# Splitting the source rows inside the first dense range of a layer, and pausing after every gather: one change to a three-layer relational graph convolution

## The chip, the cores and the metric

The kernel runs on one core of one Trainium2 chip. The metric is the device time of one execution in microseconds (us). Engines are named as the profile names them: PE is the matrix engine and PEld its weight loads, DVE the vector engine, ACT the scalar engine, POOL the GpSimd engine, SP the sync engine, which only issues DMAs here.

## The reference

There are 6250 nodes with 128 features and 100000 edges, sorted by destination, with one of four relations each. The destinations are drawn as the square of a uniform number, so low nodes get many edges and high nodes few. Three layers run one after the other:

```python
def _rgcn_conv(x, edge_index, edge_type, W, root, bias):
    src, dst = (edge_index[0], edge_index[1])
    x_src = x[src]
    out = x @ root + bias
    for r in range(N_REL):
        mask = (edge_type == r).astype(x.dtype)
        s = jax.ops.segment_sum(x_src * mask[:, None], dst, num_segments=N_NODES)
        c = jax.ops.segment_sum(mask, dst, num_segments=N_NODES)
        mean = s / jnp.maximum(c, 1.0)[:, None]
        out = out + mean @ W[r]
    return out
for l in range(N_LAYERS - 1):
    x = jax.nn.relu(_rgcn_conv(x, edge_index, edge_type, weights[l], roots[l], biases[l]))
x = _rgcn_conv(x, edge_index, edge_type, weights[-1], roots[-1], biases[-1])
result = layernorm(x_initial + x)
```

## The kernel before, in words

Nodes lie in 49 blocks of 128, edges in 196 groups of 512, each of four tiles of 128 edges. Each layer splits its edges in two.

- **Sparse groups (items `S`).** For each tile POOL issues one indirect DMA (`gather`, L740) that fetches 128 rows of the table `ytab` (each node's row times each relation's weights) into one slot of `ring`, which holds nine groups. DVE builds a selection matrix `S` for the tile (L1370), and PE multiplies the two into a partial sum (L909), one group of four tiles to one item. Layer 0 has 138 such groups, layers 1 and 2 have 119 each, the last of them with two tiles: 474 gathers a layer. After gathers POOL clears a small tile `pause` (`rest`, L730): in layers 0 and 1 once behind each gather, in layer 2 four times behind each group's four gathers. Gather `n` waits until PE has done group `n - 9`.
- **Dense ranges (items `C`).** The most crowded edges lie in up to nine ranges. For each range a matrix of counts, 128 destinations by all sources, is multiplied with the source rows themselves: 25 pieces `C` to a range, two blocks of 128 sources to a piece, two matmuls of 512 columns to a block (L993), because the source rows are held in `xs` as a high and a low part. Layer 0 builds and uses five ranges, layer 1 loads those five from `a_dram` and builds four more, layer 2 loads all nine. ACT turns a loaded piece into fp32 (`turn`, L1069, from `aring`, which holds two chunks of two pieces each). `P`, `N`, `M`, `F` and `G` prepare a range and close it.
- **Row items (`X`).** There are 13 of them in a layer, four blocks each: SP loads the rows from `hrows` into `xst` (`x_load`, two buffers), ACT writes the high part (L1076) and DVE the low part (L1515). An `X` of layer l waits until every dense matmul of layer l-1 is done (`s_dn`).
- **Ends of blocks (`E`, in the last layer `L`).** When all sums of a block have been added (items `A`, DVE L1392), DVE applies relu (L1510), PE multiplies with the next layer's weights (L785 to L791), ACT evacuates (L1022 to L1027), and SP stores the new `ytab` and `hrows` rows. The blocks that dense ranges feed (0 to 4 in layer 0, 0 to 8 in layer 1) come late, after the last `G`. The first gather of a layer waits for all stores of the layer before (`y_stored`).

The planner `schedule` writes one list of items per layer; PE, ACT, DVE and SP each walk it in order, POOL walks the gathers on its own. The planner reckons with costs of its own (`GATHER`, 1.25 to a tile in layers 1 and 2), and in those layers spreads the dense items by due times, so that they end `ENDING` before the gathers do:

```python
pace = max(1.0, (sum(ntile) * gather - ENDING) / sum(max(cost(li, it)) for it in dense)) if li else 1.0
```

With `ENDING` at 50 the dense items of a later layer are spread over 592.5 - 50 = 542.5 of the planner's units, and its list places the last dense piece of layer 1 behind `S111` and that of layer 2 behind `S105`.

The row items of layers 1 and 2 stand outside the dense list. In the lists of before the end of layer 0 reads `F4 X1.2 X1.3 X1.4 X1.5 G4 E29 S104 ... E31 X1.6 E0 E1 E2 E3 E4 ... E43 X1.9 ... E47 X1.10 E48 X1.11 X1.12`, and layer 1 begins `X1.1 X1.0 C0.0 C0.1`. The end of layer 1 reads `F8 X2.3 X2.4 X2.5 X2.6 X2.7 X2.8 E40 S112 ... E43 X2.9 E0 ... E8 S117 S118 ... E47 X2.10 E48 X2.11 X2.12`, and layer 2 begins `X2.2 X2.1 X2.0 C0.0`.

Of the kernel before, what the change touches and what calls it, by code (L numbers as in the profile page):

```python
# [20 lines left out]
NL = 3  # L21
# [5 lines left out]
SPAN = 116  # L27
START_PE, START_POOL = 205.0, 95.0
BANK = 4
LAG, ENDING, BEHIND, SPREAD, TURN = 12.0, 50.0, 20.0, 10.0, 6.0  # L30
CH, PIECE, TAHEAD = 4, 2, 3
GATHER = 1.36, 1.25

# [76 lines left out]
def schedule(pl, R):  # L110
# [22 lines left out]
            return m * 0.44, 0.0, 0.4 * m  # L133
        return {"N": (0.0, 2.0, 0.0), "M": (0.5, 0.0, 0.6), "F": (0.0, 0.7, 0.0), "G": (0.9, 0.6, 0.0)}[it[0]]

    split = []
    for li in range(NL):
        W, KH, sparse = pl.W[li], pl.KH[li], pl.sparse[li]
        NS = len(sparse)
        ntile = [min(4, pl.NT - 4 * g) for g in sparse]  # L140
        gather = GATHER[li > 0]
        start = START_PE if li == 0 else 0.0
        pe = dve = act = start
        pool = START_POOL if li == 0 else 0.0
        arrive, eaten, items = [], [], []
        rows = [("X", li, b) for b in reversed(range(NX)) if b not in split]
        if li:
            items += rows
        rows = [b for b in range(-(-KH // 4), NX)] if li < NL - 1 else []
        split = []  # L150
        dense = []
        bins = lambda w: [("P", w, g) for g in range(pl.win[w][0], pl.win[w][1])]
        xs = [("X", li, b) for b in range(NX)]
        if 0 in pl.built[li]:
            for n, it in enumerate(bins(0)):
                dense.append(it)
                if n % 2 and xs:
                    dense.append(xs.pop(0))
            dense += xs + [("N", 0)]
        for w in range(W):  # L160
            nxt = bins(w + 1) if w + 1 in pl.built[li] else []
            many = len(nxt)
            for k in range(NPC):
                dense.append(("C", w, k))
                if k == 6 and w:
                    dense.append(("G", w - 1))
                while nxt and (many - len(nxt)) * (NPC - 6) < many * (k + 1):
                    dense.append(nxt.pop(0))
                if k == NPC - 4:
                    dense.append(("M", w))  # L170
                    if w + 1 in pl.built[li]:
                        dense.append(("N", w + 1))
            dense.append(("F", w))
        dense.append(("G", W - 1))
        pace = max(1.0, (sum(ntile) * gather - ENDING) / sum(max(cost(li, it)) for it in dense)) if li else 1.0
        due = start
        done, late = KH, list(range(KH))
        batch, batches, added = [], [], [0, 0]
        log = [(-1e9, 0)]

        def summed(it):

            nonlocal batch
            if not batch and len(batches) > 1:
                flush()
            items.append(it)
            batch.append((it, pe))
            if len(batch) == BANK:
                batches.append(batch)
                batch = []  # L190

        def flush():
            b = batches.pop(0)
            items.append(("A", tuple(it for it, _ in b)))
            for it, _ in b:
                added[it[0] == "G"] += 1
            log.append((pe, added[0]))

        def step_pool():
            nonlocal pool  # L200
            n = len(arrive)
            if n >= NS or (n >= R and n - R >= len(eaten)):
                return False
            pool = max(pool, eaten[n - R] if n >= R else 0.0) + ntile[n] * gather
            arrive.append(pool + land)
            return True

        while True:
            while pool <= pe + 2 and step_pool():
                pass  # L210
            while batches and batches[0][-1][1] + LAG < pe:
                flush()
            if len(eaten) == NS and not dense:
                if batch:
                    batches.append(batch)
                    batch = []
                while batches:
                    flush()
            n = len(eaten)
            free = batch or len(batches) < 2  # L220
            m = added[0] if n == NS and not dense else max(c for t, c in log if t <= pe - SPREAD)
            full = pl.NB if m == NS else min(pl.need[sparse[m - 1]], pl.NB) if m > 1 else 0
            nx = dense[0] if dense else None
            x_done = not any(it[0] == "X" for it in dense)
            if rows and len(dense) < 2 and min(4 * rows[0] + 8, pl.NB) <= done:
                split.append(rows.pop(0))
                items.append(("X", li + 1, split[-1]))
            elif free and n < len(arrive) and arrive[n] <= pe:
                dve = max(dve, pe - 6) + 0.26 * ntile[n] + 0.35
                pe = max(pe, dve - 4) + 0.22 * ntile[n] + 0.1  # L230
                eaten.append(pe + 0.3)
                summed(("S", n))
            elif x_done and li < NL - 1 and done < full:
                items.append(("E", done))
                done += 1
                pe += 1.4
                act = max(act, pe) + 1.4
            elif li == NL - 1 and x_done and done < full and (full - done >= 4 or full == pl.NB):
                take = min(4, full - done)
                items.append(("L", tuple(range(done, done + take))))  # L240
                done += take
                pe += 0.9
            elif late and added[1] == W and full >= KH:
                if li < NL - 1:
                    items += [("E", k) for k in late]
                    pe += 1.4 * len(late)
                else:
                    items += [("L", tuple(late[a:a + 4])) for a in range(0, len(late), 4)]
                    pe += 0.25 * len(late)
                late = []  # L250
            elif nx and (free or nx[0] != "G") and (n == NS or nx[0] == "X" or due <= pe):
                dense.pop(0)
                if nx[0] == "G":
                    summed(nx)
                else:
                    items.append(nx)
                if nx[0] == "F" and nx[1] + 1 < W and not pl.second[li][nx[1]] and not pl.second[li][nx[1] + 1]:
                    due = max(due, pe + (TURN if li else TURN / 2))
                p, d, a = cost(li, nx)
                due = max(due + pace * max(p, d, a), pe - BEHIND)  # L260
                dve, act = max(dve, pe - 4) + d, max(act, pe - 4) + a
                pe = max(pe + p, dve - 1, act - 1)
            elif n < NS or dense:
                if not free:
                    pe = batches[0][-1][1] + LAG + 0.1
                elif n < len(arrive) and arrive[n] > pe:
                    pe = min(arrive[n], max(due, pe + 0.1)) if nx else arrive[n]
                elif not step_pool():
                    assert nx
                    pe = due  # L270
            elif late or done < pl.NB:
                raise AssertionError
            else:
                break

        layers.append(items)
# [3 lines left out]
def rgcn_kernel(nc, x, src, dst, typ, weights, roots, biases, c_ident, c_iota, c_tri, c_col, c_need,  # L280
                c_most, c_iota16, out):
    N, E = x.shape[0], src.shape[0]
    pl = Plan(N, E)
# [105 lines left out]
    with ctx:  # L389
# [240 lines left out]
        def sp_fast(e):  # L630
# [25 lines left out]
            for li, items in enumerate(layers):  # L656
                order = [(w, k) for w in range(pl.W[li]) if w not in pl.built[li] for k in range(NCH)]
                if li:

                    before = chunk_no[li, 0, 0]  # L660
                    for s in range(AS):
                        e.wait_ge(s_as[s], 16 * len(range(s, before, AS)))
                    for w, k in order[0:AS]:
                        load_chunk(li, w, k)
                    order, loaded = order[AS:], AS
                zb = 0

                def z_load(b):
# [10 lines left out]
                for it in items:  # L679
                    if it[0] == "X":  # L680
                        n = x_no[it]
                        if it[1]:
                            x_load(n)
                        elif n + XS < NX:
                            x_load(n + XS)
                    elif it[0] == "C":
                        _, w, p = it
# [45 lines left out]
        def gather(e, n):  # L733
# [3 lines left out]
            for i, t in enumerate(tiles[g]):  # L737
# [2 lines left out]
                e.indirect_dma_start(ring[0:m, at:at + P], None, Y[li % 2],  # L740
                                     bass.IndirectOffsetOnAxis(ap=idxc[0:m, t:t + 1], axis=0)
                                     ).then_inc(s_ring[n % R], 16)
                if li < NL - 1:
                    rest(e)
            if li == NL - 1:
                for i in range(4):
                    rest(e)

        def gpsimd_engine(e):
            tail = FULL // 32 * 32  # L750
# [217 lines left out]
        def pe_chunk(e, li, it):  # L968
# [6 lines left out]
            if kc == 0:  # L975
# [1 line left out]

                last = [v for v in range(w) if pl.second[li][v] == pl.second[li][w]]
                e.wait_ge(q["s_fd"], f_no[li, ("F", last[-1])] + 1 if last else wbase[li])
                if li:  # L980
                    e.wait_ge(q["s_xw"], NX * (li + 1))
            if f == 0:
                e.wait_ge(q["s_xw"], ks[-1] // 4 + 1)
            built = w in pl.built[li]
            bank = banks_of(li, w)

# [734 lines left out]
```

## Time and profile before

| | |
|---|---|
| median of 3 runs | 2609.86 us (2605.98 to 2610.18) |
| the profiled execution's own time | 2602.84 us |
| its span, first to last instruction | 2601.0 us |
| busy: POOL / PE / DVE / ACT | 1888.5 / 1717.0 / 1250.5 / 1009.5 us |
| TensorE clock granted, mean | 0.798 of full speed |

Times in the rows are counted from the start of the span. A row of instructions ends with the idle time of its engine just before it and what ended that idle time; "issue" is time in which the engine waited for nothing that the profile shows.

### The profile page before, as it was taken

How to read it: one execution, taken by the hardware profiler on the slowest of the kernel's cores; microseconds unless marked ns; L12 is line 12 of the kernel's file. 1: busy time of each engine (PE TensorE's matmuls, PEld its weight loads, DVE VectorE, ACT ScalarE, POOL GpSimd, SP SyncE). 2: the span in 40 equal slices, each digit the busy share in tenths (PEclk: the TensorE clock that was granted, in tenths of full speed). 3: DMA queues.
4: the chain of work that ended last, by engine and by line, in shares of the span. 5: the costliest groups of instructions: out<-in, count | busy, mean ns of one | idle time of the engine just before them, and what ended most of it. 6: DMA issues, size and time to landing. Idle time of an engine off the chain costs nothing.

```text
span 2601.0 us, 29065 instructions
## 1 busy us (share of the span) xinstructions
PE 1717.0 (66%) x7831; PEld 1208.1 (46%) x7831; DVE 1250.5 (48%) x4096; ACT 1009.5 (39%) x1499; POOL 1888.5 (73%) x3006
## 2 busy tenths in 40 slices
PE   7415665788888644468886776766476667766663
PEld 4203332455555433346664454544265555555552
DVE  4988884988775423212255464544132133222223
ACT  4200011455677510336545454555353333333310
POOL 0475998887887688287888888874177777777775
PEclk9756575998998876679889787888788888788875
DMA  6201222333444432347643333433454444454422
GB/s 202 102 19 38 63 67 72 101 115 107 139 148 138 141 96 74 116 140 207 188 134 119 107 125 112 137 122 125 141 176 135 126 144 146 139 148 139 139 81 64
DMA packets 164859, 314.38 MB, mean 121 GB/s; under 512 B 34816, under 2 KB 85120, under 8 KB 164692
## 3 DMA queue, kind: packets, MB, share of 16 engines
q1 hardware_dynamic: 113096, 210.74, 24.0%
q0 software_dynamic: 47936, 98.12, 14.5%
q10 hardware_dynamic: 3660, 3.60, 0.5%
q8 instruction: 67, 1.10, 0.2%
q14 instruction: 100, 0.82, 0.1%
HBM read 206.52 MB, written 105.80 MB: 120 GB/s over the span
## 4 chain that ended last, share of the span: by engine, by line
PE 28%; POOL 24%; issue 16%; DVE 15%; another core or an unknown queue 6%; ACT 5%; DMA 4%; DVEq 1%; ACTq 1%; SPq 0%; POOLq 0%
POOL ring L740 20%; PE psD L993 8%; POOL pause L730 5%; PE psGR L909 3%; PE psT L1009 3%; PE psRB L909 3%; PE psT L785 2%; DVE S L1370 2%; ACT afull L1093 2%; PE psY L785 2%; DMA xst<-hrows 2%; DVE V L1421 2%; PE psY L1009 1%; DMA aring<-a_dram 1%
## 5 line engine op out<-in xcount | busy, mean ns | idle before, releaser
L740 POOL DMA_INDIRECT ring<-ytab,idxc x1498 | 1522.2, 1016 | 671.3 <-issue 286.4
L993 PE MATMUL psD<-afull,xs 128*128 128x512 f32 (+1 forms) x1666 | 629.2, 504 | 173.4 <-issue 78.3
L1370 DVE TENSOR_SCALAR S<-iota,relc,wc 128x128 f32<-128x128 f32 x1498 | 424.2, 368 | 265.1 <-remote 92.6
L993 PEld LDWEIGHTS psD<-afull,xs 128*128 128x128 f32 (+1 forms) x1666 | 355.4, 225 | 275.3 <-issue 156.9
L1069 ACT ACTIVATE afull<-aring 128x1024 fp32r<-128x1024 f16 (+1 forms) x350 | 344.6, 1033 | 329.3 <-DMA aring<-a_dram 80.8
L730 POOL MEMSET pause<- 1x160 int32 x1500 | 366.9, 245 | 20.8
L909 PE MATMUL psGR<-S,ring 128*128 128x128 f32 x1480 | 253.0, 326 | 163.0 <-DMA ring<-ytab,idxc 123.7
L909 PE MATMUL psRB<-S,ring 128*128 128x128 f32 x1516 | 248.5, 316 | 149.3 <-DMA ring<-ytab,idxc 131.8
L909 PEld LDWEIGHTS psGR<-S,ring 128*128 128x128 f32 x1480 | 234.2, 235 | 194.1 <-issue 166.3
L909 PEld LDWEIGHTS psRB<-S,ring 128*128 128x128 f32 x1516 | 230.8, 226 | 180.4 <-issue 132.3
L1420 DVE TENSOR_SCALAR V<-iota,recs 128x128 f16<-128x128 f16 x588 | 162.6, 277 | 264.1 <-remote 108.1
L1093 ACT ACTIVATE afull<-psT 128x512 fp32r<-128x512 f32 x295 | 171.0, 593 | 214.5 <-remote 105.2
L1097 ACT ACTIVATE aring<-afull 128x1024 f16<-128x1024 f32 (+1 forms) x225 | 234.1, 1040 | 21.0 <-ACT afull L1093 0.4
L1421 DVE TENSOR_SCALAR V<-iota,recs 128x512 f16<-128x512 f16 x588 | 212.3, 361 | 0.0
L993 PE MATMUL psB<-afull,xs 128*128 128x512 f32 (+1 forms) x588 | 181.1, 457 | 8.2 <-issue 4.9
L1009 PE MATMUL psT<-V 128*128 128x512 f16 x390 | 151.5, 425 | 21.3 <-issue 13.9
L1076 ACT ACTIVATE xs<-xst 128x512 fp32r<-128x512 f32 (+1 forms) x39 | 23.6, 605 | 332.0 <-DMA xst<-in_x 251.1
L993 PEld LDWEIGHTS psB<-afull,xs 128*128 128x128 f32 (+1 forms) x588 | 123.7, 223 | 38.6 <-issue 7.7
L785 PE MATMUL psT<-wt,node 128*128 128x512 f32 (+1 forms) x134 | 90.7, 766 | 74.3 <-DVE node L1510 54.6
L785 PE MATMUL psY<-wt,node 128*128 128x512 f32 (+1 forms) x160 | 95.5, 682 | 64.2 <-DVE node L1510 42.5
L1392 DVE TENSOR_TENSOR node<-node,psRB 128x128 f32 x199 | 57.1, 287 | 157.6 <-issue 76.3
L1093 ACT ACTIVATE afull<-psY 128x512 fp32r<-128x512 f32 x146 | 86.4, 592 | 87.0 <-remote 43.1
(198 smaller groups left out, 1516.7 us busy)
## 6 DMA issues: line engine op xcount, KB each, us to landing
aring<-a_dram SPq DMA_DIRECT2D x168, 512.0 KB
a_dram<-aring SPq DMA_DIRECT2D x108, 512.0 KB
ytab<-yst SPq DMA_DIRECT2D x144, 256.0 KB
ring<-ytab,idxc POOLq DMA_INDIRECT x1498
hrows<-yst SPq DMA_DIRECT2D x96, 64.0 KB
xst<-hrows SPq DMA_DIRECT2D x24, 256.0 KB
xst<-in_x SPq DMA_DIRECT2D x12, 256.0 KB
yst<-in_x SPq DMA_DIRECT2D x11, 256.0 KB
```

Source lines behind the costliest of these rows:

```text
L730: e.memset(pause[:], 0).then_inc(q["s_rest"], 1)
L740: e.indirect_dma_start(ring[0:m, at:at + P], None, Y[li % 2], bass.IndirectOffsetOnAxis(ap=idxc[0:m, t:t + 1], axis=0)).then_inc(s_ring[n ...
L785: e.matmul(y_bank(li, k)[0:bw[k], :], h, wt[:, li].rearrange("i r o -> i (r o)"), start=True, stop=True).then_inc(q["s_ym"], 1)
L909: last = e.matmul(o, ring[0:m, at:at + P], S[0:m, n % NS, i, :], start=(i == 0), stop=(i == len(tiles[g]) - 1))
L993: last = e.matmul(bank[:], xs[0:m, s, i, :], a, start=(i == 0 and s == 0), stop=(i == NB - 1 and s == 1))
L1009: e.matmul(tbank(u)[:], ohs[:, v % NO, :], ohk[:, v % NO, :], start=(j == 0), stop=(j == c - 1)).then_inc(q["s_bd"], 1)
L1069: e.activation(afull[:, n % AF, 0:m, :], aring[:, cc % AS, o:o + m, :], ACT.Copy).then_inc(q["s_cv"], 1)
L1093: e.activation(afull[:, n % AF, j, :], tbank(u)[:], ACT.Copy).then_inc(q["s_tA"], 1)
L1097: e.activation(aring[:, cc % AS, half:half + m, :], afull[:, n % AF, 0:m, :], ACT.Copy).then_inc(q["s_cv"], 1)
L1370: last = e.tensor_scalar(S[:, n % NS, i, :], iota[:], relc[:, t:t + 1], wc[:, t:t + 1], ALU.is_equal, ALU.mult)
L1420: e.tensor_scalar(ohs[:, v % NO, :], iota16[:, 0:P], recs[:, 0, at:at + 1], None, ALU.is_equal)
L1421: e.tensor_scalar(ohk[:, v % NO, :], iota16[:], recs[:, 1, at:at + 1], None, ALU.is_equal).then_inc(q["s_oh"], 1)
```

## The change

The row items of layers 1 and 2 leave the ends of the layers. They are put into the first dense range of their own layer, one ahead of every second piece, in rising order of blocks; a piece then waits only for the rows that it reads, and SP loads the first two sets of rows at the layer's start, each later one when the item two before it comes up. The late blocks of a layer are closed one by one, with other items allowed between them, not in one run. `ENDING` goes from 50 to 100, so the dense items of the two later layers are spread over 492.5 units where they had 542.5. In the last layer `rest` stands behind every gather, as in the other layers. The code of the loads and waits is brought into line with that.

```diff
-LAG, ENDING, BEHIND, SPREAD, TURN = 12.0, 50.0, 20.0, 10.0, 6.0
+LAG, ENDING, BEHIND, SPREAD, TURN = 12.0, 100.0, 20.0, 10.0, 6.0
...
-    split = []
...
-        rows = [("X", li, b) for b in reversed(range(NX)) if b not in split]
-        if li:
-            items += rows
-        rows = [b for b in range(-(-KH // 4), NX)] if li < NL - 1 else []
-        split = []
...
             for k in range(NPC):
+                if li and w == 0 and k % 2 == 0:
+                    dense.append(("X", li, k // 2))
                 dense.append(("C", w, k))
...
-            if rows and len(dense) < 2 and min(4 * rows[0] + 8, pl.NB) <= done:
-                split.append(rows.pop(0))
-                items.append(("X", li + 1, split[-1]))
-            elif free and n < len(arrive) and arrive[n] <= pe:
+            if free and n < len(arrive) and arrive[n] <= pe:
...
             elif late and added[1] == W and full >= KH:
                 if li < NL - 1:
-                    items += [("E", k) for k in late]
-                    pe += 1.4 * len(late)
+                    items.append(("E", late.pop(0)))
+                    pe += 1.4
+                    act = max(act, pe) + 1.4
                 else:
...
-                late = []
-            elif nx and (free or nx[0] != "G") and (n == NS or nx[0] == "X" or due <= pe):
+                    late = []
+            elif nx and (free or nx[0] != "G") and (n == NS or (nx[0] == "X" and not li) or due <= pe):
...
                     order, loaded = order[AS:], AS
+                    for n in range(NX * li, NX * li + min(XS, NX)):
+                        x_load(n)
...
                     if it[0] == "X":
                         n = x_no[it]
-                        if it[1]:
-                            x_load(n)
-                        elif n + XS < NX:
+                        if n % NX + XS < NX:
                             x_load(n + XS)
...
-                if li < NL - 1:
-                    rest(e)
-            if li == NL - 1:
-                for i in range(4):
-                    rest(e)
+                rest(e)
...
-                if li:
-                    e.wait_ge(q["s_xw"], NX * (li + 1))
-            if f == 0:
-                e.wait_ge(q["s_xw"], ks[-1] // 4 + 1)
+            if w == 0:
+                e.wait_ge(q["s_xw"], NX * li + ks[-1] // 4 + 1)
```

## Rows read from the trace of the kernel before

**Rows 1.** The page, part 1: busy us, share of the span, instructions.
```profile
PE 1717.0 (66%) x7831; PEld 1208.1 (46%) x7831; DVE 1250.5 (48%) x4096; ACT 1009.5 (39%) x1499; POOL 1888.5 (73%) x3006
```
**Rows 2.** Stretches: busy of PE, PEld, DVE, ACT, POOL; clock, DMA share, GB/s.
```profile
881.00:1086.90 205.90, 94.02 (x403) 67.17 (x402) 56.49 (x208) 33.34 (x85) 120.16 (x202) 0.70 0.30 88
...
1096.30:1795.90 699.60, 525.73 (x2417) 373.51 (x2417) 305.28 (x1123) 367.58 (x522) 566.19 (x934) 0.85 0.45 140
1795.90:1872.30 76.40, 37.82 (x151) 22.40 (x150) 18.70 (x65) 24.11 (x62) 0.02 (x1) 0.73 0.35 114
...
1872.30:2578.00 705.70, 457.80 (x2003) 370.43 (x2003) 201.24 (x745) 233.05 (x251) 556.14 (x944) 0.79 0.46 136
```
**Rows 3.** Timeline of POOL in layer 2: first group, one amid, last group.
```profile
1872.28 0.96 POOL L740 DMA_INDIRECT ring<-ytab,idxc  x1 [83.34 <-DMA hrows<-yst]
...
2202.49 0.95 POOL L740 DMA_INDIRECT ring<-ytab,idxc  x1 [0.17 <-issue]
...
2207.18 1.06 POOL L730 MEMSET pause<- 1x160 int32 x4
2208.41 0.95 POOL L740 DMA_INDIRECT ring<-ytab,idxc  x1 [0.17 <-issue]
...
2578.02 0.95 POOL L740 DMA_INDIRECT ring<-ytab,idxc  x1 [0.17 <-issue]
```
**Rows 4.** Timeline of POOL early in layer 1, two groups' first gathers.
```profile
1103.30 0.95 POOL L740 DMA_INDIRECT ring<-ytab,idxc  x1 [0.16 <-issue]
...
1108.64 0.95 POOL L740 DMA_INDIRECT ring<-ytab,idxc  x1 [0.16 <-issue]
```
**Rows 5.** POOL by line, 1086.9 to 1140, then 1144 to 1790: busy, mean ns, idle.
```profile
L740 POOL DMA_INDIRECT ring<-ytab,idxc x40 | 38.3, 958 | 53.1 <-DMA hrows<-yst 46.8 <-issue 6.3
L730 POOL MEMSET pause<- 1x160 int32 x39 | 8.8, 226 | 0.0
...
L740 POOL DMA_INDIRECT ring<-ytab,idxc x434 | 422.1, 972 | 121.0 <-issue 66.7 <-remote 39.3 <-PE psGR L909 8.1
L730 POOL MEMSET pause<- 1x160 int32 x434 | 106.3, 245 | 0.2
```
**Rows 6.** Waits of PE in layer 2: us in total, times, longest.
```profile
PE psRB L909 <- DMA ring<-ytab,idxc: 111.4, 43, 6.0
PE psGR L909 <- DMA ring<-ytab,idxc: 105.3, 44, 5.7
```
**Rows 7.** Timeline of PE around the row items of layers 1 and 2.
```profile
895.40 2.07 PE L785 MATMUL psY<-wt,node 128*128 128x512 f32 x2 [11.49 <-DVE node L1510]
...
1062.12 2.08 PE L785 MATMUL psT<-wt,node 128*128 128x512 f32 x2 [9.83 <-DVE node L1510]
...
1075.44 2.04 PE L785 MATMUL psY<-wt,node 128*106 128x512 f32 x2 [5.69 <-DVE node L1510]
...
1096.33 1.19 PE L993 MATMUL psD<-afull,xs 128*128 128x512 f32 x2 [18.25 <-ACT afull L1069]
...
1810.86 2.07 PE L785 MATMUL psY<-wt,node 128*128 128x512 f32 x2 [14.96 <-DVE node L1510]
...
1829.00 2.07 PE L785 MATMUL psT<-wt,node 128*128 128x512 f32 x2 [5.77 <-DVE node L1510]
...
1860.69 2.04 PE L785 MATMUL psT<-wt,node 128*106 128x512 f32 x2 [5.92 <-DVE node L1510]
```
**Rows 8.** Timeline of POOL at the end of layer 0 and the start of layer 1.
```profile
900.10 1.03 POOL L740 DMA_INDIRECT ring<-ytab,idxc  x1 [16.15 <-PE psRB L909]
...
1086.94 0.96 POOL L740 DMA_INDIRECT ring<-ytab,idxc  x1 [46.79 <-DMA hrows<-yst]
```
**Rows 9.** A row item's price: ACT timeline, the chain's slowest load, the busiest DMA stretch.
```profile
1799.48 0.63 ACT L1076 ACTIVATE xs<-xst 128x512 fp32r<-128x512 f32 x1 [3.64 <-DMA xst<-hrows]
...
1079.07 7.91 DMA xst<-hrows
...
1170.00:1235.00 65.00, 55.89 (x273) 43.37 (x272) 16.24 (x57) 40.55 (x42) 50.78 (x86) 0.97 0.71 208
```

## The prediction

> **What bounds the kernel now.** I read the busy shares first. POOL is the busiest engine, at 73% [rows 1], which is not yet a bound; so I asked for the stretches between the first gather of one layer and that of the next, and then for what each engine waited for in them.
>
> Three stretches behave differently. In layer 2, from the first gather at 1872.28 to the last group's at 2578.02, there are 118 steps of a group in 705.7 us, 5.98 us each, and one step amid them, 2202.49 to 2208.41, takes 5.92 with nothing but issue in between [rows 3]. PE meanwhile waits 111.4 + 105.3 = 216.7 us for gathered rows [rows 6]. Layer 2 is bound by POOL's own instructions.
>
> In layer 1 the same 434 gathers and single pauses fill the 646 us from 1144 to 1790, 1.49 us each or 5.95 to a group, but 39.3 + 8.1 us of that are waits that end with PE or with something that the profile can't name [rows 5]; early in the layer, where nothing holds POOL, a group takes 1108.64 - 1103.30 = 5.34 us [rows 4]. So here POOL could go faster, and is held by the nine slots of the ring, which PE frees in its own order. PE issues for 525.7 of 699.6 us in this stretch [rows 2], the rest being short waits on ACT and DVE in an order that can't be left.
>
> The third kind is the end of a layer. POOL is idle for 46.79 us ahead of layer 1 [rows 8] and for 83.34 ahead of layer 2 [rows 3]. PE works for 37.8 of the 76.4 us between the last dense matmul of layer 1 and the first gather of layer 2 [rows 2]. It waits there for DVE, and what stands ahead of DVE's relu in the order is a row item: 14.96 us behind `X2.3` to `X2.8`, 5.77 behind `X2.9`, 5.92 behind `X2.10`; in layer 0 it is 11.49 behind `X1.2` to `X1.5`, 9.83 behind `X1.9`, 5.69 behind `X1.10` [rows 7].
>
> **The change part by part.**
>
> *Pauses in layer 2.* No instruction is added or taken; four pauses in a row become one behind each gather. The row costs 1.06 us, and each gather that follows another directly waits 0.30 more to issue, which makes 5.92 [rows 3]. With single pauses a group takes 5.34 undisturbed [rows 4]. Over longer stretches of the same pattern it is 4 x (0.958 + 0.226 + 6.3/40) = 5.37, and in the thick of layer 1, waits on others left out, 4 x (0.972 + 0.245 + 66.7/434) = 5.48 [rows 5]. These are the bounds. DVE is busy for 44% of that thick part and for 29% of layer 2 [rows 2]; I take 5.44. The gain is 118 x (5.98 - 5.44) = 64 us, between 59 and 76, if PE keeps up. PE's own work in layer 2 is about 705.7 - 216.7 = 489 us, 4.1 us to a group; with the dense items pulled into the first 96 groups, where they were in the first 106, it is some 4.6, still under 5.44, and nine slots of ring level it. If that cover is gone, POOL runs at layer 1's 5.95 and the gain is 4 us.
>
> On the pauses a rule speaks against the change. The gather and the pause are both longer where DVE is busier: 958 to 972 ns, and 226 to 245 ns [rows 5]. The Trainium skill (SBUF — State Buffer, Who interferes with whom) says that a DVE instruction in a two-port mode keeps the port pair that it shares with GpSimd for its whole length, and that the other engine then fully blocks. By that rule four separate pauses meet such holds more often than four in a row; at layer 1's rate the sum for the pauses would be 59 us where I take 64.
>
> *Row items out of the end of layer 0.* The three waits above, 11.49 + 9.83 + 5.69 = 27 us, go. The first also holds a group back, and POOL's 16.15 us wait at 900.10 with it [rows 8], so the gain could be 16.15 + 9.83 + 5.69 = 32; if the tail is set by PE's other work, it is the last two alone, 15.5. I take 27.
>
> *Row items out of the end of layer 1.* 14.96 + 5.77 + 5.92 = 27 us [rows 7], at least the first 15. Layer 1 also begins sooner: its first dense matmul starts at 1096.33, 9.4 us behind the first gather [rows 7, 8], since the chunk loads stand behind all 13 row loads in SP's queue. Now chunks and two row loads go out first, on rows stored long before; I take 6 of the 9.4. In layer 2 the same is worth nothing, for POOL is the bound there.
>
> *Row items in the first dense range.* 13 loads of 256 KB, 13 splits on ACT at 0.63 us [rows 9] and as many on DVE now stand among 25 pieces. In layer 2 PE's waits for gathers cover them; without that cover they would cost what they cost layer 1. There the busiest stretch already moves 208 GB/s at a DMA share of 0.71 [rows 9]; a row load on top of each 512 KB chunk makes 768 KB of 512. The 3.3 MB at 208 GB/s are 16 us, the upper bound; hidden they are 0. I take 8, since the share would come near one. Behind a late `X` stand, on PE, its two pieces and then the next group, whose slot POOL needs.
>
> *Late blocks one by one.* 9 blocks in layer 1, 5 in layer 0: the same instructions, in a stretch where gathers come every 5.34 us or more. 0 if hidden; 9 x 2.08 us, a first matmul at the lower clock [rows 7], or 19, if each stands alone. I take 4.
>
> *`ENDING`.* 50 units at 5 to a group let the dense items end ten groups sooner. In layer 1 PE's list holds the same work in another order: 0. The 47 us of POOL's waits there [rows 5] bound it; half of them either way, 24.
>
> Sum: layer 0 -27; layer 1 -27 - 6 + 8 + 4 = -21; layer 2 -64; together -112 us. Of the profiled execution's 2602.84 that leaves 2491; that execution lay 7 us under the median of the runs shown, by which it would be 2498. I give 2494.
>
> **The rivals.**
>
> *PE takes POOL's place in layer 2.* For it: in layer 1 POOL is held at 5.95 with PE issuing 75% of the time, and in the shortened layer 2 PE would issue 458 of 642 us, 71%, more while the dense items last. Against it: layer 2 has no `E`, and its groups never wait for a slot now. Layer 2 gains 4, not 64: 2554.
>
> *The first range of layer 1 is bound by loads.* For it: share 0.71 before any row load [rows 9], ACT's in-order queue, where a row item stands behind conversions that wait for the next chunk. Against it: row loads are asked for two items ahead. If the 13 pairs take 3 us more each and the late blocks their full 19, layer 1 ends 40 us longer in place of 21 shorter: 2555. The Trainium skill (DMA: Bandwidth & Descriptors, Issuing engines are not separate DMA queues) has it that DMAs of all issuing engines run on the same 16 engines and interleave, so gathers would be slowed along with chunks.
>
> *More is freed than I count.* With the dense items over sooner the ring empties, and POOL's 47 us of waits in layer 1 go as well: 2449.
>
> *Slower.* One mechanism: SP walks one list, and each row load waits there for the item two before it, behind a chunk load that waits for ACT. If no trip overlaps another, a pair of pieces waits for a load and both splits. A load in a busy stretch took 7.91 us [rows 9], about 9.2 with the splits; a pair now takes about 2.9 (273 matmuls in 65 us, 12 to a pair with its share of groups) [rows 9]. That costs 13 x 6.3 = 82 us in layer 1 in place of the 8 counted, still less than the 112 + 8 = 120 that it would have to eat up. From 12.1 us to a pair it decides, 13 x (12.1 - 2.9) = 120; at 13 it would be 131 in place of 8, 2494 + 123 = 2617. The two loads in flight speak against it.
>
> **How the numbers follow.** The forecast has 0.56, with its own range of 2465 to 2525; PE as the bound 0.16, loads 0.11, more freed 0.10, slower 0.05; 0.02 is left for sums that cancel. The range takes in the first three and the upper half of the fourth: 2446 to 2558. A measurement tells this kernel from no change at about 0.2%, 5 us; by the same cases faster has 0.93, same 0.02, slower 0.05.
>
> **What would show it.** Steps of 5.4 us between groups in layer 2, pauses one at a time, and PE still waiting for gathered rows, though less than 217 us. POOL's idle time ahead of layer 1 near 30 us and ahead of layer 2 well under 60. No relu that waits behind a row split at a layer's end. In the first ranges, little waiting of PE for ACT or of ACT for `xst`. It would be wrong if groups in layer 2 wait for slots, if a gather grows well past 0.97 us there, or if the first range of layer 1 stretches by tens of us.

## The result and the profile after

| | before | after |
|---|---|---|
| median, 8 runs each | 2610.11 us (2602.65 to 2617.53) | 2521.41 us (2507.77 to 2529.59) |
| ratio to before | 1 | 0.966, 95% interval 0.9637 to 0.9682 |
| profiled execution, its span | 2602.84, 2601.0 us | 2526.44, 2524.6 us |
| first gather of layer 1 | 1086.94 us | 1062.16 us |
| first gather of layer 2 | 1872.28 us | 1803.93 us |
| last group's first gather | 2578.02 us | 2489.12 us |

The kernel is 89 us faster; 112 were forecast. The first gathers cut the span into layers. Up to layer 1's the changed kernel saves 24.8 us. Layer 1 takes 741.8 where it took 785.3, 43.6 less by the unrounded rows. Layer 2 takes 720.7 to the end where it took 728.7, 8.0 less. Together 76.4, the difference of the spans; the profiled executions lie 7 us under their median before and 5 over it after, hence 76 here and 89 above.

The stretches of the changed kernel, in the columns of [rows 2]: layer 1 from its first gather to its last group's, from there to layer 2's first gather, and layer 2 to its last group's:

```profile
1062.20:1772.80 710.60, 528.21 (x2472) 372.36 (x2472) 317.70 (x1158) 384.49 (x563) 573.48 (x945) 0.86 0.47 146
1772.80:1803.90 31.10, 18.43 (x95) 12.04 (x95) 8.42 (x36) 9.57 (x28) 2.36 (x4) 0.87 0.47 155
1803.90:2489.10 685.20, 451.35 (x1977) 357.16 (x1977) 195.72 (x717) 237.36 (x258) 559.53 (x944) 0.76 0.48 141
```

The timeline of POOL, the rows that answer to [rows 3, 8]:

```profile
1062.16 0.96 POOL L734 DMA_INDIRECT ring<-ytab,idxc  x1 [30.24 <-DMA hrows<-yst]
...
1772.79 1.01 POOL L734 DMA_INDIRECT ring<-ytab,idxc  x1 [0.16 <-issue]
...
1803.93 0.96 POOL L734 DMA_INDIRECT ring<-ytab,idxc  x1 [28.61 <-DMA hrows<-yst]
...
2489.12 0.95 POOL L734 DMA_INDIRECT ring<-ytab,idxc  x1 [0.16 <-issue]
```

POOL's idle time ahead of layer 1 falls from 46.79 us to 30.24 and ahead of layer 2 from 83.34 to 28.61. Inside layer 1 nothing is won: the groups take 710.6 us where they took 699.5, 11 us more. All of that layer's gain lies behind its last group's first gather, 31.1 us where it was 85.9.

Layer 2 is the surprise. Its 118 steps take 685.2 us, 5.81 each, where 5.44 was forecast. POOL by line in layer 2, and PE's longest waits there, in the columns of [rows 5] and [rows 6]:

```profile
L734 POOL DMA_INDIRECT ring<-ytab,idxc x472 | 451.8, 957 | 154.0 <-issue 73.7 <-remote 46.1 <-DMA hrows<-yst 28.6
L724 POOL MEMSET pause<- 1x160 int32 x472 | 109.1, 231 | 0.1
```

```profile
PE psGR L899 <- issue: 49.9, 59, 1.8
PE psD L981 <- issue: 47.0, 31, 9.1
PE psRB L899 <- issue: 37.9, 43, 4.3
PE psB L981 <- issue: 35.7, 26, 10.1
PE psD L981 <- ACT afull L1057: 20.0, 2, 13.6
```

The 217 us in which PE waited for gathered rows [rows 6] are gone from the list. In their place stand 49.9 + 47.0 + 37.9 + 35.7 = 170.5 us of idle time for which the profile finds no cause. That can also be a wait whose signal the trace lacks: of the 7584 signals of landing that the code asks for in layer 2 (16 to each of 474 gathers) the trace of before holds 4040, this one 1472. POOL now waits 46.1 us for what the profile can't name, as it did in layer 1 [rows 5]: the ring is full. Behind the last group's first gather 35.5 us are left where 23.0 were, since the groups that lie in the ring are still to be summed; that gives back 12.5 of the 20.5 us won before.

### The profile page after: what moved, and what is told of

Same layout as the page of the kernel before. It is cut to its first block, busy times and chain, and to the rows that moved or that the text cites. A ratio compares the mean times of both kernels' runs of the same rounds, so it can differ in the third digit from the quotient of the medians.

```text
span 2524.6 us, 29108 instructions
## 1 busy us (share of the span) xinstructions
PE 1688.3 (67%) x7831; PEld 1188.1 (47%) x7831; DVE 1248.5 (49%) x4096; ACT 1007.9 (40%) x1499; POOL 1893.1 (75%) x3004
## 4 chain that ended last, share of the span: by engine, by line
PE 38%; issue 20%; DVE 13%; another core or an unknown queue 11%; POOL 7%; ACT 6%; DMA 3%; DVEq 1%; ACTq 1%; SPq 0%; POOLq 0%
PE psD L981 11%; POOL ring L734 6%; PE psB L981 5%; PE psGR L899 4%; PE psRB L899 4%; PE psT L997 3%; DVE S L1358 3%; DMA aring<-a_dram 3%; PE psY L775 2%; ACT afull L1081 2%; ACT afull L1057 2%; PE psT L775 2%; PE psY L997 1%; DVE V L1409 1%
## 5 line engine op out<-in xcount | busy, mean ns | idle before, releaser
L981 PE MATMUL psD<-afull,xs 128*128 128x512 f32 (+1 forms) x1666 | 615.8, 493 | 232.8 <-issue 130.0
L981 PEld LDWEIGHTS psD<-afull,xs 128*128 128x128 f32 (+1 forms) x1666 | 342.4, 216 | 341.9 <-issue 201.5
L899 PEld LDWEIGHTS psGR<-S,ring 128*128 128x128 f32 x1480 | 240.5, 234 | 117.5 <-issue 93.2
L1503 DVE TENSOR_TENSOR xs<-xst,xs 128x512 fp32r<-128x512 f32 (+1 forms) x39 | 25.6, 658 | 180.0 <-ACT xs L1064 102.3
L1380 DVE TENSOR_TENSOR node<-node,psRB 128x128 f32 x199 | 57.1, 287 | 114.4 <-issue 73.9
```

Source lines behind the costliest of these rows:

```text
L899: last = e.matmul(o, ring[0:m, at:at + P], S[0:m, n % NS, i, :], start=(i == 0), stop=(i == len(tiles[g]) - 1))
L981: last = e.matmul(bank[:], xs[0:m, s, i, :], a, start=(i == 0 and s == 0), stop=(i == NB - 1 and s == 1))
```

## The experiments

Runs of one group below were made on one chip and share its times of the kernel before; ratios of different groups can be compared only roughly, as run 5 shows. So most readings are by stage, from one profiled execution each. Stages of identical code differ between executions on one chip too: layer 0 by 7.8 us (runs 5 and 8), layer 1 by 4 to 5 (runs 5, 7 and 8; 9, 10 and 11).

**Parts undone or done alone (before on this chip 2594.82 us).**

*1. The pauses alone.* The kernel before, with `rest(e)` behind each gather in layer 2.

```diff
-                if li < NL - 1:
-                    rest(e)
-            if li == NL - 1:
-                for i in range(4):
-                    rest(e)
+                rest(e)
```

> The kernel before with one part of the change alone: in layer 2 a pause behind each gather instead of four behind a group. Theory A (PE takes POOL's place: the time saved on pauses comes back as waits for slots of the ring): groups of layer 2 step by 5.8 to 5.9 us, POOL waits for slots, the whole gains 8 to 20 us, 2590 to 2602. Theory B (the pauses are worth what was forecast, and in the changed kernel the row items and earlier dense items of layer 2 ate it): steps of 5.4 us with PE waiting for gathered rows, 2546.

2586.46 us, ratio 0.996 (0.9942 to 0.9978): 8.4 us. The groups of layer 2 take 680.4 us, 5.77 each, with POOL waiting again:

```profile
L740 POOL DMA_INDIRECT ring<-ytab,idxc x473 | 452.0, 956 | 208.6 <-DMA hrows<-yst 86.3 <-issue 72.3 <-remote 46.0
```

So neither the row items nor the earlier dense items ate the 59 to 76 us of the forecast; they were never there. The same row shows POOL idle for 86.3 us ahead of layer 2, which is the tail of layer 1 with nothing moved out of it.

*2. Four pauses in a row in the changed kernel* (the diff above, reversed).

> The changed kernel with this one part undone: four pauses behind a group in layer 2. Theory A (PE is the bound of layer 2 with single pauses): the groups step by 5.95 to 5.98 us, PE waits for gathered rows again, and the kernel is 8 to 21 us slower than the changed one, 2529 to 2542. Theory B (crowded layer 2): the crowding stays, the pauses come on top or hide behind it, 2521 to 2585, and the ring stays full.

2508.83 us, 0.9661 (0.9636 to 0.9687), under the range of both theories, whose times were reckoned from another chip; the stages decide. The ring is empty again, the groups step by 704.8 / 118 = 5.97 us, and PE waits 241 us for rows. Layer 2 takes 727.9 us to the end; in the two runs of the changed kernel on this chip with single pauses (3 and 4) it takes 717.0 and 715.3. So the pauses are worth 11 to 13 us. POOL's own price is (448.9 + 106.7 + 20.3 + 128.0) / 118 = 5.97 us a group, from its first two rows here; the other two are PE's waits:

```profile
L734 POOL DMA_INDIRECT ring<-ytab,idxc x472 | 448.9, 951 | 157.0 <-issue 128.0 <-DMA hrows<-yst 27.7 <-PE psGR L903 1.2
L724 POOL MEMSET pause<- 1x160 int32 x472 | 106.7, 226 | 20.3
```

```profile
PE psGR L903 <- DMA ring<-ytab,idxc: 126.1, 45, 4.8
PE psRB L903 <- DMA ring<-ytab,idxc: 115.0, 42, 4.9
```

Layer 2 of this kernel also has the row items in its first range. With 727.9 us against 728.7 before, on another chip, they cost nothing there that shows; nor do they under single pauses, 717.0 in run 3 against 715.6 in run 1, on this one.

*3. `ENDING` at 50 in the changed kernel.*

```diff
-LAG, ENDING, BEHIND, SPREAD, TURN = 12.0, 100.0, 20.0, 10.0, 6.0
+LAG, ENDING, BEHIND, SPREAD, TURN = 12.0, 50.0, 20.0, 10.0, 6.0
```

> The changed kernel with the old ENDING of 50. Theory A (ending the dense items sooner is what freed the extra 25 us at the end of layer 1): a sum of the last groups of layer 1 waits 45 us or more behind its rows' landing again, where it is 20 in the changed kernel, and the time is 2540 to 2550. Theory B (the extra comes with the single late blocks or the row items): 2515 to 2526.

2522.73 us, 0.9706 (0.9677 to 0.9735). POOL's idle time ahead of layer 2 is 50.3 us, where run 1 had 86.3 and run 2, with `ENDING` at 100, has 27.7:

```profile
L734 POOL DMA_INDIRECT ring<-ytab,idxc x21 | 20.2, 961 | 54.4 <-DMA hrows<-yst 50.3 <-issue 3.1 <-remote 1.0
```

The row items are worth 36 us of that idle time and `ENDING` 23. Over the whole of layer 1, on this chip: 788.6 us in run 1, 748.6 here, 732.2 in run 2. So 40.0 for the row items with the single late blocks, 16.4 for `ENDING`. The sums of layer 1's last nine groups start 31 us behind the end of their rows' packets, on average, not the 45 that was expected, and 21 in run 2: theory A has the direction, the size is smaller.

*4. The late blocks in one run.*

```diff
-                    items.append(("E", late.pop(0)))
-                    pe += 1.4
-                    act = max(act, pe) + 1.4
+                    items += [("E", k) for k in late]
+                    pe += 1.4 * len(late)
+                    late = []
```

> The changed kernel with the late blocks of dense ranges in one run again, as before. Theory A (they are worth nothing or up to 5 us by themselves): 2517 to 2526. Theory B (spreading them is what emptied the ring at the end of layer 1): 2540 to 2550, with POOL waiting for slots behind the run of blocks. If each late block stood alone as a cost, this run would be up to 19 us faster: 2502.

2494.79 us, 0.9609 (0.9577 to 0.9641), under all that was expected and 14 us under run 2, of which the pauses explain 11 to 13. The stages can't confirm that split: the profiled execution is the slowest of the six, 2513.06 us, and spans 2511.2 us where run 2's spans 2511.4. In it layer 2 takes 715.3 us where run 2 has 727.9, layer 1 takes 734.2 against 732.2, and layer 0 is 10.3 us longer. By its median the late blocks one by one gain nothing on this chip.

**What holds layer 2 (another chip, before 2596.98 us).**

*5. The changed kernel itself.*

> The changed kernel itself, unedited, beside the others of this call on one chip. Expected 0.966 of the kernel before, 0.9637 to 0.9682, and in the profile layer 2 again at 5.7 to 5.85 us a group with the ring full.

2489.0 us, 0.9584 (0.9556 to 0.9612): outside the interval of the first measurement. The same program gains 89 us on one chip and 108 on another. Layer 2's groups take 681.1 us, 5.77 each.

*6. Runs 2 and 4 together*, both diffs.

> The changed kernel with two parts undone: the late blocks in one run, and four pauses behind a group in layer 2. If the two add up (the run alone gave 0.961 of the kernel before, the four pauses 0.966, as the changed kernel), about 0.961. Theory A (layer 2 ends within 10 us of the same time whichever of POOL and PE holds it): 0.958 to 0.965, layer 2 at 5.97 us a group. Theory B (a ring that is full is by itself a loss): below 0.958.

2516.69 us, 0.9686 (0.9661 to 0.9711), 27.7 us slower than run 5 and outside both expectations. Layer 2 makes up 14.8 of it (726.4 against 711.6) and layer 1 another 14.2 (742.0 against 727.8). So here the run of late blocks costs 14 us, and in run 4 nothing: their worth, 0 to 14, is not settled.

*7. Pauses twice as long.*

```diff
-                rest(e)
+                rest(e, 320 if li == NL - 1 else PAUSE)
```

> The changed kernel with each pause of layer 2 twice as long, 320 elements, still one behind each gather, so that POOL needs some 6.0 us for a group as before the change. Theory A (PE's answers come late because PE is behind): PE waits for gathered rows, a group is summed 2 to 4 us after it lands, engines that wait for PE go on at once, and the time is that with four pauses, 0.966 to 0.970. Theory C (the pauses between gathers disturb PE): PE's answers stay 5 to 10 us late, and the time is above 0.972.

2503.57 us, 0.9643 (0.9619 to 0.9667), a little under theory A's range and 14.6 us slower than run 5. The groups take 698.2 us, 5.92 each, with a pause still behind each gather. PE's idle time without a cause is gone from the list, and PE waits for rows. POOL's two rows, then PE's longest waits:

```profile
L734 POOL DMA_INDIRECT ring<-ytab,idxc x472 | 451.7, 957 | 106.5 <-issue 76.2 <-DMA hrows<-yst 30.1 <-PE psRB L899 0.2
L724 POOL MEMSET pause<- 1x320 int32 x472 | 171.8, 364 | 0.0
```

```profile
PE psRB L899 <- DMA ring<-ytab,idxc: 115.2, 41, 4.6
PE psGR L899 <- DMA ring<-ytab,idxc: 100.9, 43, 4.8
PE psD L981 <- ACT afull L1057: 13.6, 1, 13.6
PE psRB L899 <- DVE S L1358: 9.4, 2, 5.1
```

POOL's own price is 4 x (0.957 + 0.364) + 76.2 / 118 = 5.93 us. So the place of the pauses between the gathers does PE no harm. A group every 5.92 us leaves PE 216 us to wait, and one every 5.38, which POOL could deliver, finds it late.

*8. Half of the dense matmuls left out in layer 2.*

```diff
-                for s in range(2):
+                parts = 2 if li < NL - 1 else 1
+                for s in range(parts):
...
```

> The changed kernel with the low half of the node rows left out of the dense matmuls of layer 2: 441 fewer matmuls there, some 100 us of PE by the records, and the same gathers, pauses, conversions and loads. Theory A (PE's own work is what holds layer 2 with single pauses): the groups step by 5.4 us, PE waits for gathered rows, layer 2 is 40 us shorter, the whole 2475 to 2490 on a chip where the changed kernel takes 2521. Theory B (loads, conversions or POOL itself hold it): steps stay at 5.75 or more.

2497.65 us, one run. The stretch of layer 2 has 1546 matmuls in place of 1977 and PE is busy for 365 us in place of 451, and the groups take 676.2 us, 5.73 each:

```profile
1788.40:2464.60 676.20, 365.26 (x1546) 285.80 (x1546) 197.72 (x717) 237.31 (x258) 560.27 (x945) 0.70 0.48 143
```

Theory A falls: with half of the dense work gone the step is 0.04 us shorter than in run 5, on the same chip.

**A floor, or a state that feeds itself (a third chip, before 2615.67 us).**

*9. Pauses of 240 elements* (as 7, with 240).

> The changed kernel with each pause of layer 2 at 240 elements, between the 160 of the change and the 320 of the run before, so that POOL alone would need about 5.65 us for a group. Theory A (PE cannot do a group of layer 2 in less than some 5.75 us): the ring fills as with 160, answers late by 5 us and more, steps 5.75. Theory D (PE can do it in less, and is slow only once it has fallen behind): PE waits for gathered rows, steps of 5.65, layer 2 some 10 to 15 us shorter than with 160 elements, and 30 shorter than with 320.

2531.06 us, 0.9671 (0.9633 to 0.971). POOL's own price is 4 x (0.957 + 0.300) + 73.9 / 118 = 5.65 us, and the groups take 688.9 us, 5.84 each, with POOL waiting, as by theory A:

```profile
L734 POOL DMA_INDIRECT ring<-ytab,idxc x473 | 452.7, 957 | 131.7 <-issue 73.9 <-DMA hrows<-yst 34.7 <-remote 21.8
L724 POOL MEMSET pause<- 1x240 int32 x472 | 141.5, 300 | 0.1
```

*10. Long pauses behind the first 24 groups alone.*

```diff
-                rest(e)
+                rest(e, 320 if li == NL - 1 and n < sbase[li] + 24 else PAUSE)
```

> The changed kernel with pauses of 320 elements behind the gathers of the first 24 groups of layer 2, where the dense items stand closest and the row items are, and 160 from there on. Theory D (PE is slow only once it is behind): after group 24 the steps are 5.4 us with PE waiting for rows, layer 2 takes 24 x 5.9 + 94 x 5.4 = 650 us to its last gather, 30 less than the changed kernel. Theory A (a floor of 5.75): the steps go to 5.4 for some ten groups until the ring is full, and to 5.75 from there; layer 2 takes 680 to 685.

2529.06 us, 0.9654 (0.9616 to 0.9692). For 24 groups PE is on time; the next ten steps take 5.35 us each, the one after them 9.39, with the ring full, and from there they average 5.84. The stretches of layer 2, in the columns of [rows 2]:

```profile
1812.00:1953.00 141.00, 92.32 (x404) 73.31 (x404) 39.71 (x127) 61.01 (x69) 125.74 (x190) 0.81 0.53 162
...
1965.00:2009.00 44.00, 17.47 (x66) 12.17 (x65) 2.33 (x8) 5.47 (x6) 38.65 (x67) 0.61 0.31 85
2009.00:2502.60 493.60, 339.98 (x1515) 275.04 (x1514) 155.70 (x594) 166.84 (x181) 398.35 (x672) 0.78 0.47 138
```

In the 44 us in which the ring fills PE is busy for 17.5, DVE for 2.3 and ACT for 5.5, and POOL gathers on. This is how PE falls behind. From 1973 to 2017 it starts weight loads and matmuls, singly or in pairs, only every 0.7 us or a multiple of that, and the eight matmuls of one group, between which the program waits for nothing, take 15 us. From the timeline of PE:

```profile
1992.29 0.37 PE L899 MATMUL psRB<-S,ring 128*128 128x128 f32 x1 [1.54 <-issue]
1994.39 0.37 PE L899 MATMUL psRB<-S,ring 128*128 128x128 f32 x1 [1.73 <-issue]
1995.80 0.37 PE L899 MATMUL psRB<-S,ring 128*128 128x128 f32 x1 [1.04 <-issue]
...
2007.02 0.37 PE L899 MATMUL psRB<-S,ring 128*128 128x128 f32 x1 [2.42 <-issue]
```

The granted clock does not start it: it is 1.00 from 1972.5 to 1975, when the starts are already that far apart, and 0.50 behind that. PE was on time before, so it is not late only because it was behind already, and it does not catch up afterwards: theory D falls.

*11. Chunk loads cut to a quarter in layer 2.*

```diff
-                e.dma_start(aring[:, cc % AS, 0:len(pl.chunks[k]), :], a_view(w, k))...
+                c = 1 if li == NL - 1 else len(pl.chunks[k])
+                e.dma_start(aring[:, cc % AS, 0:c, :], a_view(w, k)[:, 0:c])...
```

> The changed kernel with the chunk loads of layer 2 cut to their first block of four (128 KB in place of 512), the other three blocks of the chunk left as they lie: the same instructions, waits and gathers, a third of the chunk traffic. Theory B (the traffic of chunk loads beside gathers is what holds PE in layer 2): steps of 5.4 us and PE waiting for rows. Theories A and D: steps of 5.7 to 5.8 with the ring full, as in the changed kernel.

2520.41 us, one run. The DMA share of layer 2 falls from 0.48 to 0.29 and the rate from 141 to 80 GB/s, and the groups take 689.3 us, 5.84 each:

```profile
1803.40:2492.70 689.30, 460.55 (x1993) 362.19 (x1994) 202.27 (x745) 237.41 (x259) 561.23 (x945) 0.76 0.29 80
```

Theory B falls too.

**Half of the sums left out (a fourth chip, before 2606.36 us, one run).**

*12. The matmuls of two of a group's four tiles left out in layer 2.*

```diff
-                        for i, t in enumerate(tiles[g]):
+                        used = list(enumerate(tiles[g]))[:2 if li == NL - 1 else None]
+                        for i, t in used:
```

> The changed kernel with the matmuls of the last two tiles of each group left out in layer 2: 476 fewer of the short matmuls that read the ring, with the same gathers, pauses, masks, waits and dense matmuls. Theory A1 (those sums are what PE is slow at, since half of the dense matmuls made no difference): the groups step by 5.4 us and PE waits for gathered rows. Theory E (the floor of some 5.75 us a group does not lie in the amount of PE's matmuls at all, but with what comes with four gathers): steps of 5.7 to 5.85 with the ring full, as in the changed kernel.

2519.91 us, one run: 1527 matmuls in place of 1977, and 682.1 us for the groups, 5.78 each. The step is 0.03 us under that of the changed kernel, on another chip. The amount of PE's matmuls, of the dense ranges or of the ring, moves it by hundredths of a microsecond.

```profile
1806.10:2488.20 682.10, 402.48 (x1527) 304.25 (x1527) 198.24 (x727) 237.67 (x259) 560.81 (x944) 0.72 0.46 141
```

## Why the prediction was right or wrong

The time lies in the range, the direction is right, and the forecast's own range of 2465 to 2525 holds it. That is in part luck: layer 2 fell 56 us short of its term and layer 1 went 23 beyond its own, and of the 112 us the profiled executions show 76.

**Layer 0, forecast -27, measured -24.8.** No relu waits behind a row split any more. The three waits of 27 us [rows 7] were the right reading of the tail. PE waited 35.2 us for relu between 870 and 1087 us before, and waits 7.0 between 850 and 1062 now. On the chip of runs 1 to 4 the first gather of layer 1 comes 25 to 36 us sooner with the row items moved.

**Layer 1, forecast -21, measured -43.6.** The row items alone, with the single late blocks, gave 40.0 on the chip of run 3, where the forecast has -27 - 6 + 8 + 4 = -21. The first dense matmul of layer 1 now starts 4.4 us behind the first gather, where it was 9.4 [rows 7, 8]; that 5 us gain was forecast as 6. Its row in the timeline of PE:

```profile
1066.56 3.75 PE L981 MATMUL psD<-afull,xs 128*128 128x512 f32 x8 [13.52 <-ACT afull L1057]
```

The 8 us for loads in the first range and the 4 for late blocks are open. On the chip of run 3 the groups take 695.9 us there and 699.3 in run 1; in the first measurement they take 11 us more than before. One sign of being wrong that the prediction named came in part: the first range of layer 1 ends 86.8 us behind the layer's first gather, where it ended 72.7 behind it, and PE waits there for rows to be split. How much of the 14 us is wait and how much the planner's spacing was not separated. From PE's waits between 1068 and 1140:

```profile
PE psD L981 <- DVE xs L1503: 18.2, 3, 16.9
```

The gain came at the end of the layer. `ENDING`, forecast as 0 with 24 either way, is 16.4 by run 3, and PE's list shows how: its last dense piece of layer 1 now stands behind `S101`, where it stood behind `S111`, and the sums of the last nine groups are less late (31 us in run 3, 21 in run 2).

**Layer 2, forecast -64, measured -8.0.** This step failed: "I take 5.44. The gain is 118 x (5.98 - 5.44) = 64 us, between 59 and 76, if PE keeps up." POOL's own price was read well. It is 4 x (0.957 + 0.231) + 73.7 / 118 = 5.38 us to a group in the changed kernel. PE did not keep up, and the cover that the prediction named, "PE's own work in layer 2 is about 705.7 - 216.7 = 489 us, 4.1 us to a group", was no cover. (The 216.7 us are counted to the end of the kernel; in the 705.7 us themselves it is 211.7, which changes nothing.) "Groups in layer 2 wait for slots", which the prediction named as a sign of being wrong, is what came. What POOL offers and what layer 2 takes, in all forms of the pause:

| pauses of layer 2 | POOL's own price, us a group | measured step | who waits |
|---|---|---|---|
| one of 160 (changed kernel) | 5.38 | 5.81; 5.77 in run 5 | POOL, for the ring |
| one of 240 (run 9) | 5.65 | 5.84 | POOL, for the ring |
| one of 320 (run 7) | 5.93 | 5.92 | PE, 216 us for rows |
| four of 160 (run 2) | 5.97 | 5.97 | PE, 241 us for rows |

With pauses of 160 or 240 elements layer 2 averages 5.73 to 5.85 us a group in every run, whatever POOL offers. It is an average: 84 of the changed kernel's 118 steps take less than 5.6 us, and 27 take more than 6. The outcome is that of the first rival, PE in POOL's place, which left layer 2 a gain of 4 us; 8.0 came. That rival's reason, PE's issuing time, is not confirmed: with 431 or 450 matmuls fewer in the stretch the step is 5.73 and 5.78 (both cuts together were not tried).

The layer 1 of before could have warned: 5.95 a group under single pauses, and 39.3 us of POOL's waits without a name [rows 5]. The prediction put them down to PE's dense order and gave the rate to a rival at 0.16. That the same thing holds both layers is not shown.

A pause takes 231 ns in the changed kernel and 226 in run 2. The Trainium skill (SBUF — State Buffer, Who interferes with whom) would make POOL itself slower where single pauses meet a busy DVE. The trace agrees by 5 ns a pause at most, 2 us in all, and does not show that DVE is the reason; the loss is not there.

**The other rivals.** Loads in the first range stretch it, as above, and are not seen to bind the layer: its groups in runs 1 to 4 take 695.9 to 701.9 us with or without them. The Trainium skill (DMA: Bandwidth & Descriptors, Issuing engines are not separate DMA queues) has all DMAs interleave on the same 16 engines, by which chunk loads would slow the gathers beside them. The trace agrees: in run 11, with 61 GB/s less of them, a gather's last packet ends 2.33 us behind its start on POOL on average, in run 10, on the same chip, 2.76. POOL's own time for it is 959 ns, as in run 5, and the step stays. Of "more is freed than I count", the end of layer 1 came true and POOL's waits inside the layer did not go: 35.3 us without a name and 17.2 behind PE's sums in the stretch from 1110 to 1773. (Its 2449 should read 2447, 2494 less 47.)

**What stays open** is why PE slows down. The rows show how it looks. First, the answers of PE come late. In the timelines of PE and ACT the transposes of `psT` stand at 2280.09 for 1.15 us, and ACT, which waits for nothing else that can be named, takes them up at 2291.01:

```profile
2280.09 1.15 PE L916 MATMUL psT<-cinvr,ident 4*128 4x128 f32 x8
2281.17 2.11 PE L981 MATMUL psD<-afull,xs 128*128 128x512 f32 x8
2283.12 1.05 PE L899 MATMUL psGR<-S,ring 128*128 128x128 f32 x8
2283.93 0.71 PE L981 MATMUL psD<-afull,xs 106*128 106x512 f32 x2
2292.69 3.75 PE L981 MATMUL psB<-afull,xs 128*128 128x512 f32 x8 [8.05 <-ACT afull L1057]
```

```profile
2291.01 0.60 ACT L1092 ACTIVATE V<-psT 128x512 f32<-128x512 f32 x1 [10.26 <-remote]
```

Second, PE halts inside a group, where the program waits for nothing, as in run 10. In the timeline of PE the eight matmuls of one group, which take 1.05 us at 2283.12, stretch over 8 us:

```profile
2238.55 0.27 PE L899 MATMUL psGR<-S,ring 128*128 128x128 f32 x1 [0.23 <-issue]
2239.30 0.57 PE L899 MATMUL psGR<-S,ring 128*128 128x128 f32 x1 [0.48 <-issue]
2240.72 0.37 PE L899 MATMUL psGR<-S,ring 128*128 128x128 f32 x1 [0.85 <-issue]
2241.44 0.37 PE L899 MATMUL psGR<-S,ring 128*128 128x128 f32 x1 [0.36 <-issue]
2243.59 0.37 PE L899 MATMUL psGR<-S,ring 128*128 128x128 f32 x1 [1.78 <-issue]
2245.69 0.37 PE L899 MATMUL psGR<-S,ring 128*128 128x128 f32 x1 [1.73 <-issue]
2246.40 0.59 PE L899 MATMUL psGR<-S,ring 128*128 128x128 f32 x2 [0.34 <-issue]
```

Such starts, a weight load or matmul 0.66 to 0.76 us behind the one before it, can be counted over layer 2: 146 in the changed kernel, 205 in run 1, 129 in run 9, 123 in run 10, and 2, 0, 2 and 1 where POOL needs 5.9 us or more for a group (before, runs 2, 6 and 7). So they come with the pace of the gathers. In layer 1 of before, with its 5.95, there are 38, so what holds that layer may be another thing.

The place of the pauses is not the cause (run 7), and neither PE's matmuls (8, 12) nor the chunk loads (11) are by themselves: the counts are 83, 85 and 160, and the step stays. What comes with every four gathers is left: their 64 signals of landing (16 to a gather in the code), DVE's masks, the additions. None of these was varied, nor were ACT's conversions; fewer signals to a gather were not tried. Whether the recording of the trace, which keeps fewer signals at this pace (1472 of 7584, and 5324 in run 7), itself holds PE back is not tested either. No run clearly beat the changed kernel: on the chip of run 5 it is the fastest of the four, and run 4's 0.9609 lies between its two ratios, 0.966 and 0.9584.

## What to carry to other kernels

An engine that waits 217 us is not an engine with 217 us to spare: before a saving on the engine that feeds it is booked, slow the feeder down and speed it up in small steps (here the length of a pause) and see where the follower stops following. If another stretch of the same kernel already runs with the buffers full under the pattern that is planned, its rate (here 5.95, where 5.81 came) deserves more than a rival's chance, and a sum of instruction times is only the bound. The idle time at a layer's end, read from what stands ahead in the in-order list, was worth about what the waits said in layer 0 (24.8 for 27) and more in layer 1.

## What the runs showed of the hardware

- PE's steps inside a stalled group are near multiples of 0.71 us (0.72, 1.42, 2.15 between the rows above), at pauses of 160 and of 240 elements alike. They are frequent in layer 2 where gathers are offered every 5.65 us a group or faster, and all but absent at 5.9.
- A `memset` of one partition on POOL takes 231, 300 and 364 ns at 160, 240 and 320 elements, so 80 elements more lengthen it by 0.06 to 0.07 us.
- The same program gave 0.966 and 0.9584 of the kernel before on two chips, with intervals that do not meet.
